# MetaFormer block on one core: router logits from the split tokens, routing in four parts, narrow normalisation and rounding on ScalarE in the shared-expert stage

### Which function is being tuned?

```python
def _ln_t(v, eps=1e-05):
    m = jnp.mean(v, axis=-1, keepdims=True)
    s = jnp.var(v, axis=-1, keepdims=True)
    return (v - m) / jnp.sqrt(s + eps)
...
probs = jax.nn.softmax(xt @ w_router, axis=-1)          # xt: T x 512, w_router: 512 x 32
topk_p, topk_idx = jax.lax.top_k(probs, TOPK)           # TOPK = 4
topk_w = topk_p / (jnp.sum(topk_p, axis=-1, keepdims=True) + EPS)
...
mixed = jnp.einsum('tek,tki->tei', mix_sel, basis)
down = jnp.einsum('tei,ih->teh', mixed, w_down)
coeff = topk_w * expert_scale[topk_idx]
out = jnp.einsum('teh,te->th', down, coeff)
shared = jax.nn.silu(xt @ shared_w_gate) * (xt @ shared_w_up) @ shared_w_down   # 512 -> 512 -> 512
out = out + shared
...
x = x + _L1_conv_ref(_ln_c(x), ...)
t = _to_tokens(x)
t = t + _L1_ffn_ref(_ln_t(t), ...)
```

### Which lines change?

- Logits: they are made of the split tokens (xhi, xlo), in fp32r, in the chunk that they belong to, right after hidden tile f = 0. The moving tokens meet a table of 128 columns (`router`) that holds the high and the low part of the router weights; 8 matmuls take the place of 4 in fp32. The turning adds the two halves (`both`) and stands in the middle of tile f = 1.
- Routing: the one function is cut in four (`shift`, `probabilities`, `choose`, `weigh`), put between the products of the hidden tiles on VectorE; the exponential stands between the first and the second Silu on ScalarE. The turning of the coefficients and their copy go to the end of the same chunk.
- Normalisation: variance, square root and reciprocal are made for 98 x 4 numbers instead of 128 x 392, and TensorE spreads the reciprocal over the partitions after tile f = 2; the apply reads it from PSUM.
- Rounding of the hidden tiles to their high part (hh): a copy on ScalarE instead of a cast on VectorE.
- The high part of the tokens is split after the product of f = 3 instead of before it. Three small operations are added at the kernel's start for `router`, which takes memory shared with three tables used early.

```diff
--- before.py
+++ after.py
@@ -94,7 +94,15 @@
 
     ident = small("ident", [P, P], F32)
     mean_w = small("mean_w", [P, P], F32)
+    router = small("router", [P, (CT + 1) * 2 * E], F32R)
+    area = used[0]
+    used[0] -= (CT + 1) * 2 * E * 4
     ident_b = small("ident_b", [P, P], BF16)
+    amax = small("amax", [P, NBLK], BF16)
+    scl = small("scl", [P, RING, NBLK], BF16)
+    inv = small("inv", [P, NBLK], F32)
+    assert used[0] <= area
+    used[0] = area
     up_bias = small("up_bias", [P, FT], F32)
     dn_bias = small("dn_bias", [P, CT], F32)
     cbias = small("cbias", [P, CT], F32)
@@ -105,9 +113,6 @@
     gscale = small("gscale", [P, 3], F32)
     gbias = small("gbias", [P, 3], F32)
     gtmp = small("gtmp", [P, 3], F32)
-    amax = small("amax", [P, NBLK], BF16)
-    scl = small("scl", [P, RING, NBLK], BF16)
-    inv = small("inv", [P, NBLK], F32)
     std = small("std", [TT, NT], F32)
     rstd = small("rstd", [TT, NT], F32)
     stat = small("stat", [TT, 2, 2, NT], F32)
@@ -190,7 +195,9 @@
     rest = at("rest", oW + 41408, [TT, NT, E + 8], F32)
     ex = at("ex", oW + 42048, [TT, NT, E], F32)
     exs = at("exs", oW + 42560, [TT, NT, ES], F32R)
-    lgt = at("lgt", oW + 44096, [E, TC], F32)
+    lgt = at("lgt", oW + 44096, [2 * E, TC], F32)
+    both = at("both", oW + 44096 + 4 * TC, [2 * E, E], F32)
+    assert oW + 44096 + 4 * TC + 4 * E <= oG
     assert oW + 44096 + 4 * TC <= oG
     acc = at("acc", oW, [P, IT, TOK], F32)
     kwh = [at(f"kwh{i}", oG + 16384 * i, [P, 2, CT, I], F32R) for i in range(2)]
@@ -323,8 +330,8 @@
 
         return n + 1 if not isinstance(n, int) or n <= NCH else n - N_LAST + NCH + 2
 
-    def ln_apply(dve, n, dst, b=0):
-        dve.wait_ge(spread_ready, spreads(n))
+    def ln_apply(dve, n, dst, b=0, spread=None):
+        dve.wait_ge(spread_ready, spreads(n) if spread is None else spread)
         dve.wait_ge(centred, n + 1)
         nc.vector.tensor_tensor(dst, D[:], bank_rows(b), ALU.mult).then_inc(normed, 1)
 
@@ -490,6 +497,11 @@
         one = Steps(dve, "mixing_step", 0)
 
         dve.wait_ge(small_loaded, N_SMALL)
+        hi, lo = (view(router, k * E, [2 * E, CT], [1, E]) for k in (0, 1))
+        one.did(nc.vector.tensor_copy(hi, wr[:]))
+        one.did(nc.vector.tensor_copy(view(router, CT * 2 * E, [E, 2], [1, E]), wr[:, 0:2, :]))
+        one.wait()
+        one.did(nc.vector.tensor_tensor(lo, wr[:], hi.bitcast(F32), ALU.subtract))
         one.did(nc.vector.tensor_scalar(ncbias[:], cbias[:], -1.0, None, ALU.mult))
         one.did(nc.vector.tensor_scalar(alpha[:, 1:2], alpha[:, 0:1], -1.0, None, ALU.mult))
         one.did(nc.vector.tensor_tensor(amp[:], amp[:], amp[:], ALU.mult))
@@ -1507,22 +1519,24 @@
 
     def shared_tensor(pe):
         def logits(c):
-            pe.wait_ge(normed, normed_by(ND0 + c))
+            vh, vl = xparts(c)
             wait_unless_first(pe, cst_ready, c)
             for ct in range(CT):
-                mm = nc.tensor.matmul(banks[1][0:E, 0:TC], wr[:, ct, :], D[:, ct, :], start=ct == 0, stop=ct == CT - 1)
+                for v in (vh, vl):
+                    mm = nc.tensor.matmul(banks[1][:, 0:TC], router[:, ct * 2 * E:ct * 2 * E + P], v(ct),
+                                          start=ct == 0 and v is vh, stop=ct == CT - 1 and v is vl)
             mm.then_inc(lgt_ready, 1)
 
-        def turn_logits(c, b=0):
+        def turn_logits(c):
+            pe.wait_ge(pads_set, 2)
             pe.wait_ge(lgt_kept, c + 1)
             for i in range(NT):
-                mm = nc.tensor.matmul(banks[b][0:TT, i * E:(i + 1) * E], lgt[:, i * TT:(i + 1) * TT], ident[0:E, 0:E],
+                mm = nc.tensor.matmul(banks[1][0:TT, i * E:(i + 1) * E], lgt[:, i * TT:(i + 1) * TT], both[:],
                                       start=True, stop=True)
             mm.then_inc(logits_ready, 1)
 
         def turn_selected(c):
 
-            wait_unless_first(pe, cst_ready, c)
             pe.wait_ge(selected, c + 1)
             for i in range(NT):
                 mm = nc.tensor.transpose(banks[1][0:ES, i * TT:(i + 1) * TT], exs[:, i, :].bitcast(F32), ident[0:TT, 0:TT])
@@ -1531,8 +1545,6 @@
         def chunk(c, cc, par, ahead):
             first = isinstance(c, int) and c == 0
             if ahead:
-                if not first:
-                    pe.wait_ge(shifted, c + 1)
                 ln_mean(pe, c + (ND0 + 1))
             vh, vl = xparts(c)
             pe.wait_ge(d_split, c * 2 + 2)
@@ -1544,35 +1556,31 @@
                     pe.wait_ge(y_ready, c + 1)
                 elif f == 3:
                     pe.wait_ge(s_hid, c * ST + 1 + SB)
-                elif first:
-                    pe.wait_ge(shifted, 1)
                 fs = slice(f * P, (f + 1) * P)
                 three(banks[b][:, 0:TC], lambda t: swh[:, t, fs], lambda t: swl[:, t, fs], vh, vl, CT)
+                if f == 1:
+                    turn_logits(c)
                 three(banks[b + 1][:, 0:TC], lambda t: swh[:, CT + t, fs], lambda t: swl[:, CT + t, fs], vh, vl, CT).then_inc(s_pair, 1)
-                if f == 1:
-                    turn_selected(c)
-                if ahead:
-                    if f == 1:
-                        ln_var_wide(pe, c + (ND0 + 1))
-            if ahead:
-                logits(c + 1)
+                if f == 0:
+                    logits(c)
+                if ahead and f == 1:
+                    ln_var(pe, c + (ND0 + 1))
+                if ahead and f == 2:
+                    ln_spread(pe, c + (ND0 + 1))
 
             for tiles in (range(ST - 1), (ST - 1,)):
                 pe.wait_ge(s_hid, c * ST + (tiles[-1] + 1 + SB))
                 for co in range(CT):
-                    if ahead and co == 1 and tiles[0] == 0:
-                        turn_logits(c + 1)
                     cs = slice(co * P, (co + 1) * P)
                     for t in tiles:
                         for k, (w, v) in enumerate(((swh, hh), (swh, hl), (swl, hh))):
                             mm = nc.tensor.matmul(banks[4 + co][:, 0:TC], w[:, 2 * CT + t, cs], v[:, t, :],
                                                   start=t == 0 and k == 0, stop=t == ST - 1 and k == 2)
             mm.then_inc(s_down_done, 1)
+            turn_selected(c)
 
         pe.sem_inc(s_down_done, 1)
         pe.wait_ge(shared_split, NSW)
-        logits(0)
-        turn_logits(0, DBANK)
         pe.wait_ge(prelu_neg, 2 * STEPS * CT)
         chunks_ahead(pe, chunk)
 
@@ -1587,13 +1595,19 @@
 
         def keep_logits(c):
             act.wait_ge(lgt_ready, c + 1)
-            nc.scalar.activation(lgt[:], banks[1][0:E, 0:TC], ACT.Copy).then_inc(lgt_kept, 1)
+            nc.scalar.activation(lgt[:], banks[1][0:2 * E, 0:TC], ACT.Copy).then_inc(lgt_kept, 1)
 
         def residual(c, par, left):
 
             act.wait_ge(xc_ready, c + 1)
             act.wait_ge(y_stored[par], left)
             nc.scalar.activation(XC[:, par], schunk(c), ACT.Copy).then_inc(xc_kept, 1)
+
+        def hidden_hi_part(c, f):
+            act.wait_ge(s_prod, c * ST + f + 1)
+            if f == 0:
+                act.wait_ge(s_down_done, c + 1)
+            nc.scalar.activation(hh[:, f, :], sg[:, f % SB, :], ACT.Copy).then_inc(s_hi, 1)
 
         def chunk(c, cc, par, ahead):
             if ahead:
@@ -1602,101 +1616,120 @@
                 act.wait_ge(s_pair, c * ST + f + 1)
                 act.wait_ge(s_hid, c * ST + f + 1)
                 nc.scalar.activation(sg[:, f % SB, :], banks[pair_bank(f)][:, 0:TC], ACT.Silu).then_inc(s_silu, 1)
+                if f == 0:
+                    keep_logits(c)
+                hidden_hi_part(c, f)
+                if f == 0:
+                    softmax(c)
                 if ahead and f == 1:
-                    ln_std_wide(act, c + (ND0 + 1), 0)
+                    ln_std(act, c + (ND0 + 1), 0)
+                if ahead and f == 2:
                     residual(c + 1, 1 - par, (cc + par) * 16 + 16)
-                if f == 1:
-                    keep(c)
-            if ahead:
-                keep_logits(c + 1)
-                softmax(c + 1)
+            keep(c)
 
         residual(0, 0, 16)
         keep_columns(act, 1, STEPS - 1, 0, 2 * STEPS - 1)
         act.wait_ge(scan_next, 2 * STEPS * CT)
-        keep_logits(0)
-        softmax(0)
         chunks_ahead(act, chunk)
 
     RSTEPS = 11
 
     def shared_dve(dve):
-        def route(c, b=0):
+        def routing(c):
 
             one = Steps(dve, "route_step", c * RSTEPS)
-            lg = banks[b][0:TT, 0:NT * E].rearrange("p (i e) -> p i e", e=E)
+            lg = banks[1][0:TT, 0:NT * E].rearrange("p (i e) -> p i e", e=E)
 
             def each(k):
                 return view(rsum, k * NT, [1, NT], [0, E], parts=TT)
 
-            dve.wait_ge(logits_ready, c + 1)
-            one.did(nc.vector.tensor_reduce(rsum[:, 0, :], lg, AX.X, ALU.max))
-            one.wait()
-            nc.vector.tensor_tensor(ex[:], lg, each(0), ALU.subtract).then_inc(shifted, 1)
```

(123 more changed lines are left out.)

### Where does the old version spend its time?

The page is one execution under the profiler, slowest core; times in us unless marked ns, Lnnn a source line. Parts: engine busy times, 40 slices in busy tenths (PEclk is TensorE's granted clock), DMA queues, the critical chain, the costliest instruction groups (busy, mean ns, idle before and its releaser), DMA issues.

```text
span 1774.9 us, 25397 instructions
## 1 busy us (share of the span) xinstructions
PE 1652.8 (93%) x8966; PEld 1560.4 (88%) x8966; DVE 1155.5 (65%) x1778; ACT 506.7 (29%) x757; POOL 248.2 (14%) x146
## 2 busy tenths in 40 slices
PE   4978778899999999999889989999999999999996
PEld 3756657799999999999768878999999999999996
DVE  4889889767777776566576877554454455554453
ACT  2133221333343442588633332301111111111110
POOL 1222322222222221000222322000000000000000
PEclk7767576899999999999989999999999999999998
DMA  7443331000000000100001000120010011100897
GB/s 174 105 93 89 76 103 37 7 1 1 0 0 0 0 0 25 36 24 12 0 1 37 19 18 27 51 78 24 24 47 24 24 60 56 51 24 24 62 125 56
DMA packets 111177, 71.63 MB, mean 40 GB/s; under 512 B 74212, under 2 KB 102806, under 8 KB 110998
## 3 DMA queue, kind: packets, MB, share of 16 engines
q1 hardware_dynamic: 106327, 70.87, 19.2%
q10 hardware_dynamic: 4800, 0.09, 0.2%
HBM read 56.70 MB, written 16.19 MB: 41 GB/s over the span
## 4 chain that ended last, share of the span: by engine, by line
PE 81%; DVE 11%; issue 5%; ACT 2%; POOL 0%; ACTq 0%; DVEq 0%; POOLq 0%
PE bank L1472 35%; PE bank L1115 10%; PE bank L1105 10%; PE bank L1294 8%; PE bank L1568 4%; PE bank L777 3%; PE bank L274 2%; PE bank L761 2%; PE bank L1513 1%; PE bank L317 1%; PE bank L740 1%; PE bank L281 1%; DVE hh L1678 1%; DVE SQ L343 1%; DVE D L287 1%
## 5 line engine op out<-in xcount | busy, mean ns | idle before, releaser
L1472 PE MATMUL bank<-xhi,kwl 128*128 (+1 forms) x1024 | 349.5, 341 | 0.0
L1472 PE MATMUL bank<-xlo,kwh 128*128 (+1 forms) x1024 | 348.6, 340 | 0.0
L1472 PE MATMUL bank<-xhi,kwh 128*128 (+1 forms) x1024 | 348.3, 340 | 0.2 <-DVEq L1930 0.2
L1874 DVE TENSOR_TENSOR prod<-sgk,bank 128x392 f32<-128x392 f32 x128 | 71.9, 562 | 270.2 <-ACT sgk L1857 270.2
L1857 ACT ACTIVATE sgk<-bank 128x392 f32<-128x392 f32 x128 | 63.7, 498 | 535.8 <-PE bank L1831 280.2
L1472 PEld LDWEIGHTS bank<-xhi,kwh 128*128 128x128 f32 x1024 | 192.7, 188 | 0.5 <-issue 0.5
L1472 PEld LDWEIGHTS bank<-xlo,kwh 128*128 128x128 f32 x1024 | 192.5, 188 | 0.0
L1472 PEld LDWEIGHTS bank<-xhi,kwl 128*128 128x128 f32 x1024 | 192.2, 188 | 0.0
L1115 PE MATMUL bank<-HH,wq 128*128 128x392 f32 x512 | 184.4, 360 | 5.3 <-DVE HL L1180 5.3
L1105 PE MATMUL bank<-XH,wq 128*128 128x392 f32 x512 | 172.1, 344 | 3.1 <-DVE XH L960 3.1
L1115 PE MATMUL bank<-HL,wq 128*128 128x392 f32 x512 | 174.2, 340 | 0.0
(11 more groups left out here) (210 smaller groups left out, 2871.5 us busy)
## 6 DMA issues: line engine op xcount, KB each, us to landing
cwraw<-in_L_conv_conv_w SPq DMA_DIRECT2D x16, 576.0 KB, 3.9
kraw<-in_L_ffn_w_gate SPq DMA_DIRECT2D x16, 512.0 KB, 3.6
kraw<-in_L_ffn_w_up SPq DMA_DIRECT2D x16, 512.0 KB, 4.6
y_d<-XC SPq DMA_DIRECT2D x8, 784.0 KB, 3.9
fin<-y_d SPq DMA_DIRECT2D x8, 784.0 KB, 8.3
out<-fin SPq DMA_DIRECT2D x32, 196.0 KB, 11.2
X<-in_x SPq DMA_DIRECT2D x12, 392.0 KB, 6.3
raw<-in_L_ffn_up_kernel SPq DMA_DIRECT2D x8, 512.0 KB, 5.5
```

Source lines behind the costliest of these rows:

```text
L1472: mm = nc.tensor.matmul(dst, w(t), v(t), start=t == 0 and k == 0, stop=t == n - 1 and k == 2)
L1874: nc.vector.tensor_tensor(prod[:, f, :], sgk[:, f, :], banks[2 + f][:, 0:TC], ALU.mult).then_inc(k_prod, 1)
```

### How long did it take before?

| what | value |
|---|---|
| median of three runs | 1775.36 us (1773.49 to 1775.83) |
| the profiled execution | 1776.81 us, span 1774.9 us |
| PE busy | 1652.8 us (93%) |
| DVE busy | 1155.5 us (65%) |
| ACT busy | 506.7 us (29%) |
| POOL busy | 248.2 us (14%) |
| PE busy, 850 to 900 us | 38.98 of 50 us, granted clock 0.83 |
| PE busy, 900 to 950 us | 46.30 of 50 us, granted clock 0.96 |
| PE busy, 950 to 1000 us | 44.90 of 50 us, granted clock 1.00 |
| PE busy, 1000 to 1050 us | 47.49 of 50 us, granted clock 1.00 |
| PE busy, 1050 to 1100 us | 44.87 of 50 us, granted clock 1.00 |
| PE busy, 1150 to 1200 us | 49.78 of 50 us, granted clock 1.00 |

### What happened to the run time?

The edit saved 1.2% of the run time.

The changed kernel takes 1753.34 us (median of four runs, 1752.51 to 1754.54) against 1775.21 us before: a ratio of 0.9877, with a 95% interval from 0.9863 to 0.9891. That is 21.9 us saved, where 13 us were forecast; the time lies inside the range given. The profiled execution took 1753.1 us, with a span of 1751.3 us; PE is busy for 1647.1 us (94%), DVE for 1101.3 us (63%), ACT for 523.5 us.

What follows compares the result with a forecast made beforehand. The prediction took TensorE to bound the stage, with one wait in each chunk. Gains of 12 us (five steady chunks) and 5 us (start, chunk 0), less 3.5 us (chunk 7), about 13 us, gave 1762 us, between 1752 and 1774.

Steps and rivals of the forecast that it cites:

- what bounds the stage, and that the hole closes: TensorE bounds the stage; its 2.51 us wait per chunk for the next chunk's normalised tokens, before the fp32 logits, goes away.
- chunk 7 pays: Chunk 7, which had no logits to make, now gets logits, turning and the wait for coefficients: 3.5 us lost.
- the steady chunk: A chunk of 33.96 us should fall towards 30.6 us; five such chunks gain about 2.4 us each, 12 us.
- a wait of about 0.7 us before the spreading: After the third hidden tile TensorE would wait about 0.7 us for the reciprocal, which comes behind two low parts.
- the narrow variance and the spreading: On TensorE they add about as much as falls away when logits cost 1.4 us in place of 2.8.
- the 30.6 us of chunk 6: Time of chunk 6 before the change, which hardly waited; taken as what other chunks should fall towards.
- the first low part: It took 3.80 us beside a GpSimd addition; with the cast on ScalarE it should start just before that addition.
- a low part inside the addition: Strongest way to a slower kernel: exponential and second Silu 3 to 4 us later, about 1780 us; slower given 0.08.
- the start and chunk 0: TensorE begins at 893.3 instead of 896.8, and chunk 0 loses its wait as well: about 5 us gained.
- both reliefs of VectorE lie off the path: VectorE loses casts and the wide reciprocal, which were said to lie off the path; no gain was counted for them.
- 12 + 5 - 3.5: Sum of gains: five steady chunks 12 us, start with chunk 0 5 us, less 3.5 us for chunk 7; about 13 us.

### Why the gain was larger than predicted

**The main cause.** Before the change TensorE idled about 2.5 us in each steady chunk for the normalised tokens of the next chunk and then spent 2.8 us on four fp32 logits matmuls. With the logits taken from the split tokens in their own chunk, nothing is waited for and eight fp32r matmuls cost 1.43 us. The narrow normalisation takes 0.8 us of this back, and a steady chunk falls from 33.98 to 30.85 us. The move of the logits with the routing in four parts, with the wide normalisation and the rounding left on VectorE, took the kernel from 1775.87 to 1757.14 us: 18.7 us, where the whole change saves 21.9. The relief of VectorE without the move gave 4.5 us (1771.41 us). Of the whole change, the lower price of the logits is the larger part: with them issued twice the kernel took 1768.09 us beside 1755.19, 12.9 us more, of which 10.8 us lie in the stage by the two traces. How the 18.7 us divide between the logits and the routing in four parts stays open.

**Right: what bounds the stage, and that the hole closes.** The prediction had TensorE as the bound with one hole in each chunk. After the change its waits in the stage are one at the start (4.4 us) and one at the end (1.2 us), and the matmuls added by issuing the logits twice show in full in the steady chunks (30.85 to 32.4 us).

**Right: chunk 7 pays.** The prediction took off 3.5 us because chunk 7 now makes its own logits and waits for its coefficients. Measured were 26.59 to 30.10 us, 3.5 us: 1.43 for the logits, 0.81 for the turning and 1.25 for the wait.

**Mis-sized: the steady chunk.** The prediction gained 2.4 us a chunk, 12 us in five; the chunk fell from 33.98 to 30.85 us, and five gave 15.65 us. Two terms were too dear. It left a wait of about 0.7 us before the spreading, and there was none: the reciprocal ended 0.14 us before the spreading started. And it had the narrow variance and the spreading cost TensorE about as much as the cheaper logits saved, 1.4 us, where they cost 0.8: 0.61 us of variance in place of 0.69, and 0.89 us of spreading. Its 2.4 us do not follow from its own terms either. With the narrow form as dear as what the logits save, the wait of 2.5 us gone and one of 0.7 left give a gain of 1.8 us; the 30.6 us of chunk 6, with 0.7 added, give one of 2.7. Those 30.6 us run from chunk 6's gate matmuls to chunk 7's and so leave out the 0.66 us of the two matmuls for the mean that open every chunk but the last. It was luck that this hid a part of the narrow form's excess price.

**Right outcome, wrong reason: the first low part.** The prediction expected the low part of the first hidden tile to start just before GpSimd's addition because the cast had gone to ScalarE. It did start 0.47 us before it and took 0.93 us, where it had taken 3.80. But with the cast on ScalarE and the logits and the routing left as they were, it started 0.04 us behind the addition and took 3.94 us; and with the cast back on VectorE in the changed kernel, it started 0.81 us before the addition. So the move put it there. The exponential between the first two Silus means that a chunk ends with Silu's table on ScalarE, so the next chunk's first Silu needs no load, and the product comes 1.2 us sooner after the centring (3.96 us against 5.17). The prediction feared that a low part inside the addition would make the spreading wait as long as the logits did, and the kernel no faster. The runs show less. With the logits and the routing left as they were, the low part fell into the addition and the spreading waited 0.57 us. With the logits issued twice the low part started 0.95 us behind the addition and took 3.01 us, and the reciprocal still ended 0.06 us before the spreading, though TensorE's added 1.4 us of logits gave it that much more time. The changed kernel itself with a late low part was not measured.

That VectorE's operation is held until GpSimd's ends is what the Trainium skill states in "SBUF — State Buffer", section "SBUF: two separate sides": for an operation of VectorE with two inputs in SBUF, against one of GpSimd that reads SBUF, the pair of ports that the two share is an exclusive lock, taken for a whole instruction by whoever starts first. The durations here agree. Started 0.04 us behind the addition, the low part took 3.94 us and ended 0.4 us after it, where it takes 0.56 us with nothing beside it. Started 0.47 us ahead of it, the low part took 0.93 us, and the addition took 3.88 us instead of 3.55.

**Mis-sized: the start and chunk 0.** The prediction had TensorE begin 3.5 us sooner and left about 1.5 us for the wait of chunk 0, less than the 2.4 us of a steady chunk, without a reason. Measured were 4.0 us at the start (0.75 of it already before the stage) and 5.05 us in chunk 0. The hole there was longer than in the later chunks, 3.54 us, the granted clock behind it was 0.50 (1.2 GHz), and the logits took 4.40 us instead of 2.82. Without a hole the clock stayed at 1.00 there.

**Wrong: that both reliefs of VectorE lie off the path.** The prediction gave no time to the casts and the wide reciprocal that VectorE loses. For the wide reciprocal it holds, and more than that: the kernel with only the normalisation wide again took 1750.05 us, a ratio of 0.9852 (0.9836 to 0.9868) to the kernel before, where the change has 0.9877 (0.9863 to 0.9891), with a steady chunk of 30.27 us instead of 30.88. The medians are from different chips and the intervals just overlap, so the size is open, but the shorter chunk shows the direction: the narrow form costs TensorE 0.8 us in each chunk. For the casts it does not hold. With the normalisation wide, the kernel took 1750.05 us with the rounding on ScalarE and 1757.14 us with it on VectorE, on one chip: 7.1 us. With the normalisation narrow and only the rounding back on VectorE it took 1759.6 us, a ratio of 0.9906 to the kernel before against 0.9877, about 5 us more: the cast of the second hidden tile was held 1.73 us beside GpSimd (0.35 us without), and the spreading waited 0.56 us. With both reliefs taken back, it was the down matmuls that waited, up to 1.5 us in six chunks.

**How exact it was.** The steps that were too low add up: 3.7 us in the steady chunks and 4 us at the start and in chunk 0, and 0.6 us in chunk 6, which was left out of the sum. That is 8.3 of the 8.9 us by which the gain was underestimated; 0.5 us more went when 12 + 5 - 3.5 was rounded to 13. The margin that kept the spreading from waiting, 0.14 us, was not forecast, and with the rounding on VectorE it was gone.

### What carries over to other kernels?

When the bounding engine waits for data of the next iteration only to start a side computation early, look for a copy of that data which is already there in its own iteration; here the split tokens also made the matmuls half as dear. Price the side work on the bounding engine itself: a smaller operation on an engine with slack is no gain if it adds a step to the one without (here the spreading, without which the kernel took 1750.05 us). And before an operation is moved beside a GpSimd pass over SBUF, compare the two start times in the timeline: half a microsecond decided between 0.9 and 3.9 us for the low part. Whether anybody waits for it is a second question: it took 3.0 us with the logits issued twice, and the spreading, which had 1.4 us more of TensorE's work ahead of it there, hardly waited.

### What did the runs show of the hardware?

- Where a function of ScalarE stands in the order decides who pays for its table. The loads are as many as before (four in a steady chunk, 1.28 us each), but moving the exponential took one off the way from the centring to the first product. The Trainium skill gives the load itself as about 1283 ns in "ScalarE: Activation LUTs", section "What ACT_TABLE_LOAD costs", and the rows agree with 1.28 us. It adds a drain of about 1380 ns; here the load started 0.01 us after the square before it, and the Silu 1.30 us after the load's start, as the timeline of the kernel before shows, so no such drain can be seen:

```profile
1006.68 1.52 ACT L291 ACTIVATE SQ<-D 128x1568 f32<-128x1568 f32 x1 [9.94 <-DVE D L287]
1008.21 1.28 ACT L1604 ACT_TABLE_LOAD   x1
1009.51 0.50 ACT L1604 ACTIVATE sg<-bank 128x392 f32<-128x392 f32 x1
```

- A gap of 3.54 us on TensorE was followed by a granted clock of 0.50; gaps of about 2.5 us in the later chunks of the same kernel were not (1.00 from 952 to 960 us), and their logits took 2.82 us.
- At the full clock four products of 128 x 32 fp32 weights with 392 columns took 2.82 us, and eight of 128 x 128 fp32r weights with as many columns 1.43 us.
